# A GNN kernel's last edge stage: the residual's load at its own lead and place, and the block stores two steps further back

### What does this kernel compute?

```python
def _gcn_layer(x, row, col, ew, W, b):
    ...
    h = x @ W.T + b
    deg = segment_sum(ones(r.shape[0]), c, num_segments=n)[:, None]
    dis = where(deg > 0, deg ** (-0.5), 0.0)
    norm = dis[r] * w * dis[c]
    return segment_sum(norm * h[r], c, num_segments=n)
h = relu(_gcn_layer(x, row, col, edge_weight, W1, b1))
out = sigmoid(_gcn_layer(h, row, col, edge_weight, W2, b2))
...
x = _layernorm(x + _L3_gnn_ref(x, edge_index, edge_weight1, ...), axis=-1)
```

### Which lines change?

`run` gets a number of steps by which a store stays behind (`back`, 2 as before for every stage but `P_e8`, which gets 4), and each load gets its own lead in blocks. In `P_e8` step k now stores block k - 4, then loads "ld" of block k + 3, "lx" (the residual) of block k + 2, and "lf" (the factors) of block k + 3, in this order. All other stages keep store k - 2 and a lead of 3.

```diff
-            def run(P, loads, store):
+            def run(P, loads, store, back=2):
 
                 groups = P.chunks // 4
 
-                def load_all(i, u):
-                    for name, load in loads:
-                        for dst, src in load(i, u):
-                            sp.dma_start(dst, src).then_inc(P.s(f"{name}{u}"), 16)
+                def load_all(k, i=None):
+                    for name, load, lead in loads:
+                        by, u = divmod(k + lead, 4)
+                        if i is not None or k + lead < P.chunks:
+                            for dst, src in load(by if i is None else i + by if by else i, u):
+                                sp.dma_start(dst, src).then_inc(P.s(f"{name}{u}"), 16)
...
                 def known(k):
-                    if k >= 2:
-                        stores(*divmod(k - 2, 4))
-                    if k + 3 < P.chunks:
-                        load_all(*divmod(k + 3, 4))
+                    if k >= back:
+                        stores(*divmod(k - back, 4))
+                    load_all(k)
 
                 for k in (0, 1, 2):
-                    load_all(0, k)
+                    for name, load, lead in loads:
+                        if k < lead:
+                            for dst, src in load(0, k):
+                                sp.dma_start(dst, src).then_inc(P.s(f"{name}{k}"), 16)
                 for k in range(8):
                     known(k)
                 with sp.Fori(2, groups - 1) as i:
                     for u in range(4):
-                        stores(*((i, u - 2) if u >= 2 else (i - 1, u + 2)))
-                        load_all(*((i, 3) if u == 0 else (i + 1, u - 1)))
-                for k in range(4 * (groups - 1), P.chunks + 2):
+                        stores(*((i, u - back) if u >= back else (i - 1, u - back + 4)))
+                        load_all(u, i)
+                for k in range(4 * (groups - 1), P.chunks + back):
                     known(k)
...
-            run(P_e8, (("ld", load), ("lf", late), ("lx", last)), store)
+            run(P_e8, (("ld", load, 3), ("lx", last, 2), ("lf", late, 3)), store, 4)
```

More of the change, by code:

```diff
@@ L586, in store @@
                 yield table(0, n), flat(u)
-            run(P_e0, (("ld", load),), store)
+            run(P_e0, (("ld", load, 3),), store)
             P_e0.all_done(sp)
@@ L610, in store @@
                 yield X1H[n, :, :], P_h0.B["o0"][:, u, :]
-            run(P_h0, (("ld", load),), store)
+            run(P_h0, (("ld", load, 3),), store)
             P_h0.all_done(sp)
@@ L634, in store @@
                 yield table(1, n), flat(u)
-            run(P_e1, (("ld", load), ("lf", late)), store)
+            run(P_e1, (("ld", load, 3), ("lf", late, 3)), store)
             P_e1.all_done(sp)
@@ L653, in store @@
                 yield X1D[n, :, :], P_d1.B["o0"][:, u, :]
-            run(P_d1, (("ld", load), ("lf", late)), store)
+            run(P_d1, (("ld", load, 3), ("lf", late, 3)), store)
             P_d1.all_done(sp)
@@ L685, in store @@
                 yield TC[k, :, :], P_e2.B["o2"][:, u, :]
-            run(P_e2, (("ld", load), ("lf", late)), store)
+            run(P_e2, (("ld", load, 3), ("lf", late, 3)), store)
             P_e2.all_done(sp)
@@ L700, in store @@
                 yield table(2, n), flat(u)
-            run(P_e3, (("ld", load),), store)
+            run(P_e3, (("ld", load, 3),), store)
             P_e3.all_done(sp)
@@ L745, in store @@
                 yield table(3, n), flat(u)
-            run(P_e5, (("ld", load), ("lf", late)), store)
+            run(P_e5, (("ld", load, 3), ("lf", late, 3)), store)
             P_e5.all_done(sp)
@@ L786, in store @@
                 yield X3S[P_e6s.at(i, u), :, :], P_e6s.B["o0"][:, u, :]
-            run(P_e6s, (("ld", load),), store)
+            run(P_e6s, (("ld", load, 3),), store)
             P_e6s.all_done(sp)
@@ L808, in store @@
                 yield table(4, n), flat(u)
-            run(P_e7, (("ld", load), ("lf", late)), store)
+            run(P_e7, (("ld", load, 3), ("lf", late, 3)), store)
             P_e7.all_done(sp)
```

### What did one profiled run look like?

How to read it: one execution, slowest core, us unless ns; L and a number is a source line. 1 busy time by engine, 2 the same in 40 slices (tenths; PEclk the granted TensorE clock), 3 DMA queues, 4 the chain that set the end, 5 groups by cost and what they waited for, 6 DMA issues and landing times.

```text
span 3994.3 us, 50556 instructions
## 1 busy us (share of the span) xinstructions
PE 2681.7 (67%) x8442; PEld 1116.2 (28%) x8442; DVE 2334.8 (58%) x3992; ACT 2135.6 (53%) x3463; POOL 2297.2 (58%) x1910
## 2 busy tenths in 40 slices
PE   2965899896366974146888667467679984444694
PEld 1423222222121432112333332123234431211242
DVE  3986343327377866864555875534977774333474
ACT  0312677652144435967888666355258882222584
POOL 6787777778768880058870017872038882554046
PEclk9975999998588987567999778779889996665797
DMA  5339666558487965555554652766954436554332
GB/s 136 94 89 312 190 187 188 152 170 246 135 238 220 291 191 168 172 160 158 171 180 137 223 193 67 210 199 200 290 177 123 119 112 170 129 127 127 89 114 79
DMA packets 418918, 672.66 MB, mean 168 GB/s; under 512 B 111401, under 2 KB 336410, under 8 KB 418688
## 3 DMA queue, kind: packets, MB, share of 16 engines
q1 hardware_dynamic: 327360, 591.46, 48.3%
q0 software_dynamic: 91456, 80.17, 9.0%
HBM read 404.51 MB, written 296.98 MB: 176 GB/s over the span
## 4 chain that ended last, share of the span: by engine, by line
PE 23%; issue 22%; POOL 20%; DVE 12%; ACT 11%; DMA 8%; SPq 2%; DVEq 1%; POOLq 1%; ACTq 1%
POOL gat L938 17%; PE banks L1055 16%; DMA bufs<-rows 5%; ACT bufs L1433 3%; DVE bufs L2057 3%; PE banks L1076 2%; PE banks L1051 2%; DVE bufs L2042 2%; SPq L523 1%; ACT bufs L1435 1%; ACT bufs L1427 1%; DVE bufs L2045 1%; ACT bufs L1629 1%; PE banks L1045 1%; DVE bufs L2287 1%
## 5 line engine op out<-in xcount | busy, mean ns | idle before, releaser
L938 POOL DMA_INDIRECT gat<-tab,gidx x1000 | 1351.7, 1352 | 350.2 <-issue 306.1
L2057 DVE TENSOR_TENSOR bufs<-bufs 128x500 f32<-128x500 f32 x775 | 520.5, 679 | 468.1 <-DMA bufs<-rows 334.6
L1055 PE MATMUL banks<-bufs,mats 128*128 128x500 f32 (+1 forms) x1450 | 636.9, 677 | 178.4 <-DVE bufs L2393 53.8
L938 POOL DMA_INDIRECT gat<-in_x,gidx x400 | 523.3, 1308 | 140.7 <-issue 129.2
L1055 PE MATMUL banks<-bufs,J 128*128 128x500 f32 x1050 | 528.5, 630 | 53.2 <-ACT bufs L1427 51.8
L1433 ACT ACTIVATE bufs<-banks,cols 128x500 f32<-128x500 f32 x525 | 351.2, 669 | 306.7 <-PE banks L1055 306.6
L1055 PE MATMUL banks<-bufs,C 128*128 128x500 f32 x550 | 332.6, 732 | 247.0 <-DVE bufs L2057 152.7
L929 POOL COPY gidx<-src_info 125x16 int32 (+2 forms) x65 | 17.0, 262 | 758.0 <-DMA tab<-rows_out 753.7
L1015 POOL DMA_INDIRECT out<-gat,gidx x200 | 249.6, 1248 | 242.5 <-issue 229.8
L1038 PE MATMUL banks<-ident,rows_in 125*128 125x125 f32 x800 | 158.4, 340 | 331.6 <-DMA bufs<-hs 142.6
L1055 PEld LDWEIGHTS banks<-bufs,mats 128*128 128x128 f32 (+1 forms) x1450 | 198.0, 205 | 549.4 <-issue 237.7
(11 more groups left out here) (239 smaller groups left out, 4158.5 us busy)
## 6 DMA issues: line engine op xcount, KB each, us to landing
x<-bufs SPq DMA_DIRECT2D x200, 250.0 KB
bufs<-x SPq DMA_DIRECT2D x200, 250.0 KB
tab<-rows_out SPq DMA_DIRECT2D x125, 256.0 KB
rows_in<-ov SPq DMA_DIRECT2D x125, 256.0 KB
ov<-gat POOLq DMA_DIRECT2D x60, 512.0 KB
bufs<-rows SPq DMA_DIRECT2D x200, 125.0 KB, 5.2
bufs<-in_xt SPq DMA_DIRECT2D x100, 250.0 KB
out<-rows_out SPq DMA_DIRECT2D x100, 224.0 KB
```

Source lines behind the costliest of these rows:

```text
L938: po.indirect_dma_start(dst[0:TILE, u, at, :], None, source, bass.IndirectOffsetOnAxis(ap=gidx[:, u, t:t + 1], axis=0), bounds_check=bound ...
L1055: return mm(dst, w, v, start=True, stop=True)
L2057: return v.tensor_tensor(out, a, b, op)
```

### What were the times without the change?

| what | value |
|---|---|
| time, median of 3 runs | 3999.12 us (3992.02 to 4005.01) |
| profiled execution: its own time | 3995.91 us |
| its span in the profile | 3994.3 us |
| mean granted TensorE clock, share of full speed | 0.831 |
| busy, share of the span: PE, DVE, ACT, POOL | 67%, 58%, 53%, 58% |
| the 16 DMA engines, mean rate over the span | 168 GB/s |
| first and last start of `P_e8`'s line 2447 (the end of `source`), x25 | 3306.0 us, 3731.5 us |

### What was predicted before the run?

The prediction took the store order in SP's queue to bound the last edge stage: 21 x (19.9 - 11.5) = 176 us, less about one turn's gain, 168 us; 3999 - 168 = 3831 us, range 3798 to 3878.

### Did it help?

The edit saved 5.3% of the run time.

The changed kernel takes 3786.95 us, the median of 4 runs (3767.12 to 3796.98), beside 3996.21 us (3992.02 to 4005.01, 4 runs) for the kernel before: a ratio of 0.9467, 95% interval 0.9425 to 0.951, so 209 us less. Its profiled execution took 3784.97 us, with a span of 3783.3 us and a mean granted TensorE clock of 0.853.

A forecast was written before the change was run, and what follows sets the result against it.

The forecast's parts named there:

- what bound the stage: Last edge stage: SP's store of block k - 2 holds back block k + 3's loads; VectorE's 13 us wait goes.
- the rest moves along: After the last edge stage: the node stage starts earlier by as much as is gained, and the final scatters follow.
- the residual: SP's queue, last edge stage: at a lead of 2 its slot comes free in turn k, so it holds nothing.
- the turn that is left: Last edge stage after the change: a turn estimated at 11.5 us, down from 19.9 us.
- The packing: Last edge stage, DMA transfers: they cannot pack perfectly, so 10.4 us of work was put at an 11.5 us turn.
- The work: Last edge stage, DMA engines: a share of 0.52, taken as 10.4 us a turn.
- the count: Last edge stage: 22 waiting pieces, one for each of blocks 3 to 24, so 21 turns of 19.9 us.
- The rival that did not come: Last edge stage: bandwidth sets landing time, turn stays 19.9 us, time about 4000 us; chance of within 0.3% was 0.03.
- the 8.6 us that the prediction read for TensorE: Last edge stage: TensorE busy 43.20 us in 100 us, 5.0 turns, so 8.6 us a turn.

### Why was the prediction right on the cause and too cautious on the size?

**The main cause.** The kernel became 209 us faster (3996.21 to 3786.95 us) because, in the last edge stage, which takes 25 blocks in turns, the loads of a block no longer stand in SyncE's queue behind a store that can only go out one turn before they are needed. At step k of its queue SyncE had to issue the store of block k - 2, whose rows ScalarE finishes in turn k + 2, and only then the loads that turn k + 3 starts with. With the store put four steps back, and nothing else, the kernel took 3787.85 us, all of the gain.

**Right: what bound the stage.** The prediction said that this store holds the loads back, that VectorE idles 13 us a turn for it, and that a store four steps back frees the loads two turns earlier. VectorE's wait for the factor load fell from 199.4/16 = 12.5 us a turn on average to 26.9/16 = 1.7 us, and SyncE's wait at a store from 15.1 to 4.7 us. The Trainium skill, "DMA: Bandwidth & Descriptors", section "Rules for kernel authors", has the general form: issue the transfer early, compute, and wait on its semaphore late. The trace agrees: VectorE idled 13.03 us before one block's factors came, and 0.80 and 1.69 us once they were issued two turns earlier.

**Right: the rest moves along.** It said that the node stage and the scatters behind it would only start earlier. From the stage's last `source` (VectorE's first step on a block) to the end it was 262.8 us before and 263.2 us after.

**Of no effect: the residual.** The prediction described the residual's shorter lead as a part of what keeps the queue free. With the residual's new lead and place alone, and the store as before, the ratio was 1.0013 (0.9999 to 1.0026); and with the store's step alone, and the residual as before, nothing was lost. SyncE does wait for the residual's slot then, but that wait ends before the one that the next store has in the same turn.

**Wrong: the turn that is left, put at 11.5 us, measured 8.84 us.** This is the step that failed: 20 x (11.5 - 8.84) = 53 us of gain were missed by it, which put the predicted time (3831 us, 3798 to 3878) above the measured one. The mechanism was right and the size of this term was not. The estimate took the DMA engines' busy share before, 0.52 of a turn of some 20 us, as 10.4 us of work per turn, and added a tenth because the transfers "cannot pack perfectly", for which it had no row. Over exactly the 20 turns from block 4 to block 24, the traces show the term too large in both halves:

- The packing. A share of 1.0 is not the top of that column: it read 1.03 over the 20 turns after, and 1.05 in the stretch 3365 to 3500 us, where the estimate implies 0.9. The column can pass 1 and is no fraction of a limit. This is about half of the miss: 10.4 us at 1.03 would have been 10.1 us.
- The work. It was 0.49 x 19.7 = 9.7 us of share a turn before, less than in the stretch that the estimate read, and 1.03 x 8.84 = 9.1 us after. The time per byte hardly changed (3.9 us of share per MB before, 4.0 after), but a turn moved 2.29 MB instead of 2.48. GpSimd's part fell from 0.41 to 0.30 MB, SyncE's from 2.06 to 1.99 (the factor loads of 18 blocks were issued within these turns, of 20 before). GpSimd issued 120 scatters in the 20 turns before and 87 after: with less than half the time it falls behind and does the rest after the stage, where it cost nothing at the end (262.8 and 263.2 us). In 200 us of the node stage behind it GpSimd was busy 105.25 us, 83.03 us before.

These figures say where the estimate went wrong; that the transfers set the turn that is left is shown by two other kernels. With some 0.5 MB of unused loads added to each block, the turn was 10.82 us (3833.07 us), and with the loads of two of the three factor rows left out, 0.51 MB less, it was 7.31 us (3748.37 us), with gaps in the transfers and VectorE busy 88.75 of 95 us.

**By luck: the count.** The prediction read 22 pieces of the chain of waits as those of blocks 3 to 24 and reckoned with 21 turns. They were those of block 1 and of blocks 4 to 24, so the long turns are the 20 from block 4 to block 24, of 19.7 us rather than 19.9. It then took one turn's gain off for the start of the stage, which brought the count to the right 20 for another reason. So 20 x (19.7 - 8.84) = 217 us stands against the 168 us predicted.

**The rival that did not come.** The prediction's strongest rival was that earlier loads would only queue behind other transfers and leave the turn at 19.9 us. Transfers do fill the turn now, but at 8.84 us: the gaps between the bursts, about half of each turn by the share of 0.49, were filled first.

### What carries over to other kernels?

In a queue that issues in program order, look for the store that waits longest and ask which load stands behind it and how soon that load is needed; move the store back until it waits for something finished in the same step as the loads' own slots. To size the gain, take the bytes of a turn over the rate that the transfers reach inside a burst, beside the busiest engine's time per turn, and take no share of 1.0 for a ceiling before a full stretch has shown it. Here the fullest 5 us slice of each burst before moved 219 to 300 GB/s, 248 on average; 2.48 MB at that rate give an estimate of 10.0 us, nearer to the 8.84 us than 11.5, and still too long because some of the bytes moved out of the turns. Where two parts of a change both look needed, run each alone: here one was all of it.

### What did the runs show of the hardware that was not expected?

The transfer engines ran without a gap at 260 GB/s here, at 271 GB/s with the added loads, and the profile's share then read 1.05 and 1.06. Whether the engines themselves, the size of the packets or the memory behind them sets that rate, no run here tells. The Trainium skill, "DMA: Bandwidth & Descriptors", section "Specifications", gives about 358 GB/s from HBM per core; neither of these stretches came to it, and for this mix of transfers the measured rate decides. The Trainium skill, "DMA: Bandwidth & Descriptors", section "Issuing engines are not separate DMA queues", says that transfers of all issuing engines share the same 16 engines. The trace agrees: in 3365 to 3500 us SyncE's queue (88.6%) and GpSimd's (16.3%) together make up the full share.

Issuing a transfer can take much longer than usual: with the added loads the two factor loads of a block took SyncE 3.31 and 5.58 us to issue in two neighbouring turns, and 1.19 us in the changed kernel, whose transfers had no gap either. What made the difference no run here shows.

TensorE's granted clock was 0.60 of full speed over the 20 turns before, when it was idle for 10.9 us of a turn of 19.7 us, and 0.88 after, when it was idle for 3.2 of 8.84 us. Each is a mean of the two levels, 1.2 and 2.4 GHz. Its busy time per turn fell from 175.43/20 = 8.8 us to 113.05/20 = 5.7 us for the same 16 matmuls. So the 8.6 us that the prediction read for TensorE, which looked like a floor close under the transfers, was none. The Trainium skill, "TensorE: Matmul & The Clock Gate", Part 1, says that the throttled state is the default and activity releases it; the clock of these two stretches agrees.
